# Third stage: the row rounding and first products of the next chunk move into the chunk before it

## The diff under test

Step i now starts with the rounded rows of chunk i transposed and its `gate_up(0)` already issued by step i - 1. The statistics of chunk i + 1 are taken after the rounding of tile 0, the rows are normalised by ScalarE into `xa` (a new norm "x3" with its shift from GpSimd) instead of by VectorE, and rounded between tiles 2 and 3. `quantise` is split in two (`quantise_scale`, `quantise_round`) and other work stands between the halves. TensorE transposes the next rows after `down(2)` and issues the next chunk's `gate_up(0)` ahead of `hidden(3)`. The last two w2 products of a chunk go into the next step. `x1` has two buffers; Z uses `t_b` where it used `t_c` and `xa`, the circuit's scratch is `t_a` or `xc`, the transposed rows and the router products use other PSUM banks. The loop over steps is written out on every engine.

```diff
-        x1 = nxt("x1", [P, CT, D])
+        x1 = [at("x1_even", U0 + (CHUNKS - 2) * CW, [P, CT, D]), nxt("x1_odd", [P, CT, D])]
...
+        def pipeline(step):
+            for i in range(CHUNKS + 2):
+                step(i, i < CHUNKS, 1 <= i <= CHUNKS, i >= 2)
...
+        def rows_turn(c):
+            return max(PER * c, 1)
+        def tile_turn(c, t):
+            return PER * c + t + 2 + (t == CT - 1 and c < CHUNKS - 1)
...
+            def scale_norm(kind, c):
+                nm = norms[kind]
+                pool.wait_ge(s["var_" + kind], c + 1)
+                ins = nc.gpsimd.tensor_tensor(nm["rstd"][:, :], nm["var_eps"][:, :], neg_half[:, :], ALU.pow)
+                if kind in ACT_NORMS:
+                    ins.then_inc(s["scale_" + kind], 1)
+                    pool.wait_ge(s["scale_" + kind], c + 1)
+                    ins = nc.gpsimd.tensor_tensor(shift[kind][:, :], neg_mean[kind][:, :], nm["rstd"][:, :], ALU.mult)
+                ins.then_inc(s["rstd_" + kind], 1)
...
-            pool.wait_ge(s["var_x"], 1)
-            nc.gpsimd.tensor_tensor(nm["rstd"][:, :], nm["var_eps"][:, :], neg_half[:, :], ALU.pow).then_inc(s["rstd_x"], 1)
...
@@ -813,68 +805,83 @@
                             bias=shift[kind][:, t:t + 1], scale=norms[kind]["rstd"][:, t:t + 1])
                 return ins
+            def first_tile(c):
+                span(rows_turn(c), xe[:, :, :], xa[:, :, :])
+            def rounded_rows(c):
+                act.wait_ge(s["xqT_ps"], c + 1)
+                A(xqT[:, :, :], ps[:, 2:4, :], ACT.Copy).then_inc(s["xqT_ready"], 1)
             def step(i, X, Y, Z):
                 silu, hidden = ffn_steps(i)
...
                 if X:
...
+                    silu(0)
+                    tile_span(i, 0)
+                    silu(1)
                 if Y:
                     normalise("y1", t_a, y).then_inc(s["y1_normed"], 1)
...
                     act.wait_ge(s["y1_normed"], y + 1)
                     A(t_c[:, :, :], t_a[:, :, :], ACT.Identity, bias=to_round[:, 0:1], scale=INV_TWO_PI).then_inc(s["turns_ready"], 1)
                     act.wait_ge(s["turns_ready"], 2 * y + 1)
                     A(t_c[:, :, :], t_c[:, :, :], ACT.Identity, bias=to_round[:, 1:2]).then_inc(s["turns_ready"], 1)
                 if X:
...
+                    hidden(0)
                 if Y:
                     cosine(0)
                 if X:
...
+                    silu(2)
+                if ahead:
+                    normalise("x3", xa, i + 1).then_inc(s["xn_ready"], 1)
                 if X:
...
+                    tile_span(i, 1)
+                    silu(3)
                 if Y:
                     cosine(1)
+                if X:
+                    hidden(1)
                 if Y:
                     act.wait_ge(s["qcT_ps"], i)
                     A(qcT[0:QC, :], ps[0:QC, 5, :], ACT.Copy).then_inc(s["qcT_ready"], 1)
...
                     for j in range(4):
                         relu(j)
+                if Z:
+                    normalise("z2", x1[z % 2], z).then_inc(s["u_ready"], 1)
                 if X:
...
                     tile_span(i, 2)
...
+                if Z:
+                    act.wait_ge(s["uT_ps"], z + 1)
+                    if z == CHUNKS - 2:
+                        act.wait_ge(s["u_stored"], 16 * (z + 1))
+                    A(t_b[:, :, :].rearrange("p a b -> p (a b)"), psf[:, 5 * 512:7 * 512], ACT.Copy).then_inc(s["uT_f32"], 1)
+                    A(u_hi[:, :, z * CW:(z + 1) * CW], ps[:, 5:7, :], ACT.Copy).then_inc(s["uT_hi"], 1)
+                if X:
                     hidden(2)
...
+                if ahead:
+                    first_tile(i + 1)
+                    rounded_rows(i + 1)
                 if Y:
                     relu(4)
                     relu(5)
                 if X:
+                    tile_span(i, 3)
                     hidden(3)
                 if Y:
                     relu(6)
                     relu(7)
...
-            def quantise(dst, e, cc, nb, n):
+            def quantise_scale(dst, nb):
...
                 V.tensor_scalar(scl, am, -1.0 / 6, -1e-12, ALU.mult, ALU.min)
                 od.step(V.tensor_scalar(rec, am, (1.0 + 2.0 ** -22) / 6, 1e-12, ALU.mult, ALU.max))
                 od.step(V.reciprocal(am, rec))
...
+                V.tensor_tensor(v(dst), v(dst), am.unsqueeze(2).to_broadcast([P, nb, BLK]), ALU.mult).then_inc(s["scaled"], 1)
+            def quantise_round(dst, nb, n):
+                v = lambda t: t.rearrange("p (b k) -> p b k", k=BLK)
+                e, cc = flat(xe)[:, 0:nb * BLK], flat(xc)[:, 0:nb * BLK]
                 dve.wait_ge(s["span_ready"], n)
                 od.step(V.scalar_tensor_tensor(cc, e, FLOOR, dst, ALU.max, ALU.add))
                 od.step(V.scalar_tensor_tensor(cc, e, FLOOR, cc, ALU.max, ALU.subtract))
...
+                return V.tensor_tensor(v(dst), v(cc), q_s[:, 1, 0:nb].unsqueeze(2).to_broadcast([P, nb, BLK]), ALU.mult)
...
+            def gated(c, t):
                 n = CT * c + t
...
+                if n > 1:
+                    dve.wait_ge(s["hqT_ps"], n - 1)
                 dve.wait_ge(s["silu_ready"], n + 1)
...
+                V.tensor_tensor(f_t[t % 2][:, :], g_t[:, :], psf[:, 1024 + FI:1024 + 2 * FI], ALU.mult).then_inc(s["gu_used"], 1)
+            def scale_tile(c, t):
+                dve.wait_ge(s["gu_used"], CT * c + t + 2)
...
+                quantise_scale(f_t[t % 2][:, :], FI // BLK)
+            def round_tile(c, t):
+                quantise_round(f_t[t % 2][:, :], FI // BLK, tile_turn(c, t)).then_inc(s["hq_ready"], 1)
             def add_down(c, t):
...
+                hv = h[:, c * CT + t, :]
+                V.tensor_tensor(hv, psf[:, 768:1024], hv, ALU.add).then_inc(s["dn_used"], 1)
+                if t == CT - 1:
+                    dve.wait_ge(s["dn_used"], CT * (c + 1))
...
+            def tile_stats(c):
+                for t in range(CT):
+                    ins = V.bn_stats(norms["x3"]["stats"][:, t, :], h[:, c * CT + t, :])
+                od.step(ins, s["waited"])
+            def chunk_stats():
+                nm = norms["x3"]
+                for t in range(CT):
+                    ins = V.bn_aggr(nm["mv"][:, t, :], nm["stats"][:, t, :])
+                od.step(ins)
+                V.tensor_scalar(neg_mean["x3"][:, :], nm["mv"][:, :, 0], -1.0, None, ALU.mult)
+                V.tensor_scalar(nm["var_eps"][:, :], nm["mv"][:, :, 1], EPS, None, ALU.add).then_inc(s["var_x3"], 1)
+            def scale_rows(c):
+                dve.wait_ge(s["xn_ready"], c + 1)
+                quantise_scale(flat(xa), 64)
+            def round_rows(c):
+                quantise_round(flat(xa), 64, rows_turn(c)).then_inc(s["xq_ready"], 1)
+                dve.wait_ge(s["xq_ready"], c + 1)
...
             def step(i, X, Y, Z):
                 y, z = i - 1, i - 2
-                hx, hy, hz = (h[:, bass.ds(c * CT, CT), :] if there else None for c, there in ((i, X), (y, Y), (z, Z)))
...
+                cs = t_c[:, :, 0:HD]
                 if Y and not X:
                     gate_choice(0)
...
+                    gated(i, 0)
+                    scale_tile(i, 0)
                 if Y:
...
+                    add_down(y, CT - 1)
+                    norm_stats("y1", tiles(hy), "var_y1")
+                if X:
+                    gated(i, 1)
+                    round_tile(i, 0)
+                if ahead:
+                    tile_stats(i + 1)
+                    chunk_stats()
+                if Y:
+                    dve.wait_ge(s["turns_ready"], 2 * y + 2)
                     if X:
...
+                        dve.wait_ge(s["hq_ready"], CT * i + 1)
+                    less_turns(t_c[:, :, :], t_c[:, :, :], t_a[:, :, :], xc[:, :, :])
+                if Y and not X:
+                    gate_weights(0)
+                    slots(0)
                 if Z:
                     dve.wait_ge(s["w2_ready"], CT * z + CT)
                     for a, bank in ((0, 7), (2, 5)):
...
+                        ins = V.tensor_tensor(t_b[:, a:a + 2, :], ps[:, bank, :].rearrange("p (t d) -> p t d", t=2), x1[z % 2][:, a:a + 2, :], ALU.add)
                     od.step(ins, s["waited"])
...
+                    norm_stats("z1", tiles(t_b), "var_z1")
                 if Y:
                     running_products(t_c[:, :, :].rearrange("p t (g d) -> p (t g) d", d=HD), y, 0)
                     od.step(V.tensor_tensor(t_c[:, :, :], t_c[:, :, :], t_a[:, :, :], ALU.add))
                     norm_stats("y2", tiles(t_c), "var_y2")
...
+                if X:
+                    gated(i, 2)
+                    add_down(i, 0)
+                    scale_tile(i, 1)
                 if Y:
...
+                    if y > 1:
+                        dve.wait_ge(s["u_stored"], 16 * (y - 1))
+                    xy = x1[y % 2]
+                    od.step(affine_norm("y2", xy, t_c, 0, 1, y))
```

(177 more changed lines are left out.)

124 lines of the change are left out of this document (9 added, 115 removed).

## The program it belongs to

```python
# block 2: fp4 feed-forward, I = 704
def fp4_quant_dequant(x):              # blocks of 16 along the last dimension
    scale = maximum(max(abs(xb)) / 6, 1e-12)
    q = GRID[searchsorted(MID, abs(xb / scale))] * sign(xb) * scale
h = h + fp4_linear(silu(fp4_linear(ln(h), w_gate)) * fp4_linear(ln(h), w_up), w_down)
# block 3: "circuit" attention and its feed-forward, on x = ln(h)
attn_out = cumprod(cos(x.reshape(B, T, 16, 16)), -1).reshape(B, T, 256)
x1 = layer_norm(x + attn_out, gamma1, beta1)
q = cumprod(cos(x1[..., :16]), -1)
h = h + layer_norm(x1 + relu(q @ w1.T + b1) @ w2.T + b2, gamma2, beta2)
# block 4 begins: router products on ln(h), then the experts in later stages
gate = einsum('bsd,ed->bse', ln(h), Wg) + routing_bias
```

## Baseline

| what | value |
| --- | --- |
| median of 3 runs | 1695.11 us |
| the profiled execution's own time | 1697.21 us |
| its span in the trace | 1695.4 us |
| busy over the span: TensorE, VectorE, ScalarE, GpSimd | 87%, 68%, 40%, 32% |
| third stage (285 to 800 us), busy: TensorE, VectorE, ScalarE | 371.19, 376.57, 164.16 us |
| mean granted TensorE clock, whole span / third stage | 0.927 / 0.85 |

### One profiled run, no edit

How to read it: one execution, slowest core, us unless ns; L and a number is a source line. 1 busy time by engine, 2 the same in 40 slices (tenths; PEclk the granted TensorE clock), 3 DMA queues, 4 the chain that set the end, 5 groups by cost and what they waited for, 6 DMA issues and landing times.

```text
span 1695.4 us, 23795 instructions
## 1 busy us (share of the span) xinstructions
PE 1474.0 (87%) x8000; PEld 1152.4 (68%) x8000; DVE 1159.6 (68%) x2183; ACT 669.8 (40%) x968; POOL 549.1 (32%) x484
## 2 busy tenths in 40 slices
PE   5889996868695969684589999999999999999998
PEld 4754442435363636363468888888888888999997
DVE  5657774677777786864465666676676667877875
ACT  2324555232323233322211243443344346767773
POOL 1001222000101010006475234454445436666651
PEclk8969998889798979795789999999999999999999
DMA  3310001000000000000020145445445546777773
GB/s 119 130 39 0 0 1 53 1 0 1 13 1 12 0 12 0 12 1 16 29 72 20 59 149 143 129 120 147 145 100 153 143 116 205 221 224 212 220 229 119
DMA packets 53575, 142.77 MB, mean 84 GB/s; under 512 B 19410, under 2 KB 35922, under 8 KB 48068
## 3 DMA queue, kind: packets, MB, share of 16 engines
q1 hardware_dynamic: 29332, 112.48, 18.7%
q0 software_dynamic: 24192, 29.64, 9.6%
HBM read 118.47 MB, written 26.25 MB: 85 GB/s over the span
## 4 chain that ended last, share of the span: by engine, by line
PE 62%; DVE 15%; issue 12%; ACT 5%; DMA 3%; POOL 2%; SPq 1%; DVEq 0%; ACTq 0%; POOLq 0%
PE ps L335 8%; PE ps L337 8%; PE ps L336 8%; PE ps L1740 5%; PE ps L1658 4%; PE ps L1702 4%; PE ps L1885 4%; PE ps L1886 4%; PE ps L1888 3%; PE ps L1717 3%; PE ps L1622 3%; PE ps L1535 2%; DMA tabs_n<-table 2%; PE ps L1608 2%; DVE w L1436 1%
## 5 line engine op out<-in xcount | busy, mean ns | idle before, releaser
L335 PE MATMUL ps<-u_hi,w_hi 128*128 128x256 f32 (+2 forms) x968 | 336.9, 348 | 15.1 <-DVE prod_t L1456 8.4
L337 PE MATMUL ps<-u_hi,w_lo 128*128 128x256 f32 (+2 forms) x968 | 331.5, 342 | 0.0
L336 PE MATMUL ps<-u_lo,w_hi 128*128 128x256 f32 (+2 forms) x968 | 331.3, 342 | 0.0
L679 POOL DMA_INDIRECT acc<-e_rows,scatter_ids x110 | 193.6, 1760 | 298.5 <-ACT e_rows L917 194.0
L335 PEld LDWEIGHTS ps<-u_hi,w_hi 128*128 128x128 f32 x968 | 183.1, 189 | 40.3 <-DVE prod_t L1456 8.8
L1456 DVE TENSOR_TENSOR prod_t<-act_t,ps 128x512 f32<-128x512 f32 x138 | 94.7, 686 | 156.5 <-ACT act_t L895 156.1
L337 PEld LDWEIGHTS ps<-u_hi,w_lo 128*128 128x128 f32 x968 | 183.7, 190 | 23.1
L336 PEld LDWEIGHTS ps<-u_lo,w_hi 128*128 128x128 f32 x968 | 183.3, 189 | 21.4
L895 ACT ACTIVATE act_t<-ps 128x512 f32<-128x512 f32 x138 | 82.1, 595 | 270.3 <-PE ps L337 270.3
L1885 PE MATMUL ps<-w,hid_hi 128*128 128x256 f32 x552 | 154.2, 285 | 0.0
L1886 PE MATMUL ps<-w,hid_hi 128*128 128x256 f32 x552 | 153.2, 283 | 0.0
(11 more groups left out here) (289 smaller groups left out, 2907.8 us busy)
## 6 DMA issues: line engine op xcount, KB each, us to landing
raw_w<-e_w SPq DMA_DIRECT2D x39, 1416.0 KB, 6.0
raw_w<-e_w SPq DMA_DIRECT2D x39, 768.0 KB, 4.6
xT<-x_cols SPq DMA_DIRECT2D x6, 512.0 KB, 5.8
h<-x_rows SPq DMA_DIRECT2D x6, 512.0 KB, 6.6
u_dram<-x SPq DMA_DIRECT2D x6, 512.0 KB, 2.6
acc<-h SPq DMA_DIRECT2D x6, 512.0 KB, 2.6
out<-acc SPq DMA_DIRECT2D x5, 512.0 KB, 7.3
x_rows_g<-u_dram,gather_ids POOLq DMA_INDIRECT x110, 3.0
```

The costliest lines, as they stand in the source:

```text
L335: nc.tensor.matmul(outp, st_hi, mv_hi, start=start, stop=False)
L336: nc.tensor.matmul(outp, st_hi, mv_lo, start=False, stop=False)
L337: return nc.tensor.matmul(outp, st_lo, mv_hi, start=False, stop=stop)
L679: nc.gpsimd.indirect_dma_start(acc, bass.IndirectOffsetOnAxis(ap=scatter_ids[:, n:n + 1], axis=0), e_rows[:, t, :], None, compute_op=ALU.a ...
```

## A guess before measuring

The prediction took a ring of waits between in-order queues, VectorE nearest its floor, to bound each step. It took 9.5 us off 81.0, 38 us over four full steps, plus 4 for the ends: 42 us, so 1653 us, between 1628 and 1682.

## Timing with the edit

Run time went down by 1.2%.

The kernel after takes 1674.61 us (median of four runs, 1671.72 to 1677.25) against 1694.64 us beside it: a ratio of 0.988, with a 95% interval of 0.9849 to 0.991. The change is 20.0 us faster, where the prediction had 42. In its trace the first and the last copy of rows lie 338.3 us apart, as in the kernel after (338.4), and only distances within the third stage are read from it.

The account below looks back on a forecast made before the run.

Parts of the forecast that it names:

- VectorE idles 19.4 us a step, and a step is a ring of waits: Third stage: no engine full; in-order queues waiting on each other bind the 81.0 us step, VectorE working 61.6 us.
- 5 us a step from the split of the roundings: VectorE's waits for ScalarE's absolute value in mid-rounding, 7.3 us a step: other work between the halves removes 5.
- 2.5 us a step from w2(2) and w2(3): Moving these products well ahead of the sum that waited for them takes 2.5 us off 3.2 a step.
- 2 us net from the rest, since VectorE idles anew in front of the first silu: ScalarE's normalisation and TensorE's round trip for new rows beside tile 3 give 2 us a step, after new silu idling.
- 4 us more from shorter first and last steps: Third stage's two ends: the shorter first and last steps together gain 4 us beyond the full steps' 38.
- The other side: TensorE's queue: work ahead of hidden(3) waits, a step loses 2 us, kernel about 1704 us; chance of slower 0.07.

## Looking back

### Why the prediction was half right: the steps' length as forecast, by terms that cancelled, and both ends the other way

**The main cause.** The kernel is 20.0 us faster because the four full steps of its third stage are 36.7 us shorter, 9.2 us each, and because the two ends of the stage gave 14.7 us of that back. Every engine takes its queue in order, and the new order lets the engines work beside each other where they had waited: between the copies of the transposed rows of chunks 1 and 5 the stage took 320.0 us before and 283.3 after, and VectorE idled for 80.4 us of it before and 53.2 after, TensorE for 74.4 and 40.6. Four pieces of the order were undone, each starting from the kernel after at 1674.6 us:

- the next chunk's rows and first products put back behind tile 3 on all engines: 1718.4 us
- the two halves of each rounding put together again (with the rounding of tile 0 thereby ahead of the product of tile 1): 1721.6 us
- only the next chunk's first products put behind tile 3's down products: 1711.5 us
- only the last two w2 products put back at the end of their step: 1701.0 us

The losses are 43.8, 47.0, 36.8 and 26.4 us, each more than the whole gain of 20.0, and all four kernels are slower than the kernel before the change (ratios 1.0139, 1.0167, 1.0097 and 1.005). The third undoing is a part of the first, but the others are separate, so the pieces do not add. Writing out the loop on every engine made the kernel before no faster (1691.3 us, ratio 0.9998). The normalisation on ScalarE, the other places in the order and the second buffers were not undone by themselves.

**"VectorE idles 19.4 us a step, and a step is a ring of waits": right.** Over the four full steps VectorE idled 20.1 us each before and 13.3 after. Of the 36.7 us, 9.5 are less work on VectorE, in part the normalisation that moved to ScalarE, and 27.2 are less idle time. The Trainium skill, "Perfetto Trace Analysis", section "Optimization Strategy", says to find the gaps of the engine at issue and make what ends them start sooner; by that rule, the trace agrees, since its idle time shrank far more than its work.

**"5 us a step from the split of the roundings": right direction, too small, and not a separate term.** The waits for the absolute value in the middle of each rounding fell from 43.8 us in 30 times to 12.2 in 14, 5.3 us for each of the six chunks; within the four full steps they fell from 32.5 to 5.9 us, 6.7 a step. But with the halves together again the kernel lost 47.0 us, of which only 15.1 are these waits. VectorE's waits for down products rose from 13.2 to 38.5 us, those for the circuit's turns from 7.1 to 22.8, and those for the silu fell from 49.1 to 40.6. The likely reason is that VectorE then delivers later to the others and their answers come late in turn; this was not tested by itself.

**"2.5 us a step from w2(2) and w2(3)", the w2 products of a chunk's last two tiles: the size fits, the reason does not.** The wait for the sum that needs them, 10.9 us in the four full steps (2.7 a step), is gone there. With the two products back at the end of their step the kernel took 1701.0 us, 26.4 more; but the wait for the sum stayed away in the steps, so their place is not what removed it, and VectorE's growth was in the wait for the silu (49.1 to 78.0 us). The two products, 8 us, then stood between the gate products of tiles 0 and 1, and VectorE idled 9.0 us in front of the second silu, where it was 1.1 us; behind tile 1's, as the change puts them, they run beside the rounding of tile 0.

**"2 us net from the rest, since VectorE idles anew in front of the first silu": the idle time came, the net gain did not.** The wait for the silu grew from 0.2 to 26.9 us within the four full steps, 6.7 a step, and is up to 8.0 us at the end of a step. With the first products alone behind tile 3 it is 12.9 us there. Taking the waits one by one, the four steps won 26.6 us at the absolute value and 10.9 at the w2 sum; that leaves 36.7 - 26.6 - 10.9 = -0.8 us for all the rest together, the silu, the smaller waits and the 9.5 us of less work, where the forecast had 8. So the 9.5 us a step forecast against 9.2 measured are luck in part: the first term was 1.7 us a step too small, the last 2.2 us too large. This account goes by what ended each wait and not by experiments, and the undoings show that its terms hang together.

**"4 us more from shorter first and last steps": the step that failed.** The ends cost 14.7 us in place of giving 4. The first rows are copied 3.9 us later, the first step is 0.6 us shorter, and the tail, from the last rows' copy to the last copy of the stage, is 11.4 us longer. So 38 + 4 forecast stands against 36.7 + 0.6 - 3.9 - 11.4 = 22.0 of the stage, 20.0 of the medians.

At the start, the first normalisation now waits in ScalarE's queue behind two weight copies, 2.56 and 1.47 us long, and VectorE idles 7.96 us for it. From the norm's power on GpSimd to the rows' copy it is 12.9 us before and 18.1 after; the power came 1.4 us earlier, which hides a part.

In the tail, 28 indirect writes to the experts' table, about 1.26 us each, stand ahead of the last chunk's norm in GpSimd's queue in both kernels. Before, most of them ran while VectorE waited 26.9 us for the last w2 sum, and the last ended 138.6 us behind the last rows' copy; the variance of the norm came at 145.3. The change puts all 28 in one piece behind the two norms that come before, and they end at 156.9, while the variance comes at 145.5: it was ready at 786.8 us and its power started at 797.9. With 16 writes in front of the norm in place of 28 the kernel took 1661.3 us, 13.3 less, and the tail was again as long as before the change (160.3 and 160.0 us). The order of GpSimd was in the whole diff, and I had summed only the queues of VectorE and TensorE.

The Trainium skill, "PSUM — Partial Sum Buffer", section "Engine vs sequencer instructions", says that the queues of ScalarE, VectorE and GpSimd are strictly first in, first out. The trace agrees: the power whose input was ready waited 11 us for table writes that it has nothing to do with.

**The other side** was set at 1704 us, if waits in front of tile 3 on TensorE outweighed the gain. They did not: TensorE's idle time in the four full steps fell by 33.9 us, and its waits for the circuit's transposes to 20.9 us in three (one of them, 19.9, in the tail) from 41.2 in six.

**Open.** Not tried: the first normalisation ahead of the weight copies. From the norm's power to the rows' copy it is 12.9 us in the kernel before and in the same kernel with its loop written out, and 17.0 to 18.1 us in the six kernels with the new start, so the new start costs 4.1 to 5.3 us there; what of that would come back is not known. How the four places share the gain cannot be told from single undoings, as each breaks the schedule of the rest.

### What to carry to other kernels

In a software pipeline over in-order queues, a step's length is a property of the whole order: price a reordering by the idle time that it fills on the engine nearest to its floor, and do not read the worth of a piece from undoing it alone: here four pieces cost 26 to 47 us each, where the whole had gained 20. Sum the ends too, on every queue, the quiet one above all: when work shifts, look for bulk work there (here 28 table writes) that now runs on into a small operation on the path. Cut such bulk so that it fits into the gaps between the small ones; with 16 writes in the gap the kernel was 13.3 us faster.

### What was not expected of the hardware

The first products of a chunk, 12 matmuls of one form, took 7.89 us at one place of the kernel after and 4.99 us in the kernel with the next chunk's rows and products last. The windows of these two stretches show why: the mean granted clock (the number behind the five engines' busy times) was 0.63 in the one and 1.00 in the other. At 0.63 part of the stretch ran at the lower of the two levels, 1.2 GHz, the rest at 2.4. In the kernel after, TensorE had been busy for 9.07 of the 9.70 us in front of it, in the other for 5.98 of 9.00. The first fence is the kernel after.

```profile
core 0: us, PE busy (x) PEld busy (x) DVE busy (x) ACT busy (x) POOL busy (x), PEclk, DMA share, GB/s
560.00:569.70 9.70, 9.07 (x52) 7.46 (x51) 8.83 (x11) 3.87 (x6) 0.00 (x0) 0.95 0.00 0
569.70:577.70 8.00, 8.00 (x15) 3.67 (x16) 2.78 (x4) 0.31 (x1) 0.00 (x0) 0.63 0.00 0
```

```profile
598.00:607.00 9.00, 5.98 (x25) 4.28 (x24) 5.51 (x6) 3.87 (x5) 0.00 (x0) 0.84 0.00 0
607.00:612.00 5.00, 4.96 (x12) 2.20 (x12) 0.00 (x0) 0.00 (x0) 0.00 (x0) 1.00 0.00 0
```

The 2.9 us between the two lengths lie in front of the silu for which VectorE idles 8.0 us. In the next step the same products took 5.04 us, so this is not a fixed price of the order, and the kernel before had such stretches too: its first products took 7.74 us in chunk 0 and 4.99 in chunk 2.
